# Reordered row maxima, paired transposed products and a chunked last product in a graph-network kernel

## What was changed

The first row maximum of group 2 moves in front of the step that prepares group 1's next candidate, with ScalarE's order to match: exponential first, then all four evaluations. In group 1 and 2, `mixed` of the first tile moves ahead of an evaluation. In step two's last group, the four tiles are turned one after the other, and two products of 256 columns (`mix_pair`), with the node features as the stationary operand, give the transposed result directly; the row scaling moves to VectorE, and four final transposes and ScalarE's scalings go. The Sqrt table is loaded ahead. The norm's bias is added to the residual between the two steps, and no longer in each of the four `residual` calls. In the last product, the last four tiles are worked off chunk by chunk, and the result of a chunk is turned back behind the products of the next one.

```diff
 HEAD = 2
+BEHIND = 4
...
-            return 0 if u % 2 and (g == NG - 2 or st == 0 and g == NG - 1) else N
+            return 0 if u % 2 and g >= NG - 2 else N
...
-            return (u % 2) * CH if st and g == NG - 1 else turned_half(st, g, u)
+            return turned_half(st, g, u)
+        def turned_at(st, g, u):
+            if st and g == NG - 1 and u >= 2:
+                return e_at(st, g, u - 2)
+            return atT[:, (st * NB + g * GRP + u) % 2, :]
+        PAIR = 2 * P
         flags, flagT = small(32), small(32)
...
                 elif at < 2 * GRP + 2:
-                    sp.wait_ge(sg("ax"), 2 * NB - 1 + at - 2 * GRP)
+                    sp.wait_ge(sg("ax"), 2 * NB - 2)
                 elif at < 2 * GRP + 5:
...
                 elif at < NB - 1:
-                    sp.wait_ge(sg("xa_out"), 2 * NB)
+                    sp.wait_ge(sg("z_end"), 1)
                 if j >= 4:
...
                     act.wait_ge(sg("a_turned"), n + 1)
-                    if n >= 2:
+                    if n >= 2 and not (st and g == NG - 1 and u >= 2):
                         act.wait_ge(sg("ax"), n - 1)
                     o = turned_half(st, g, u)
-                    nc.scalar.activation(atT[:, n % 2, :], ps[:, o:o + N], ACT.Copy).then_inc(sg("at_out"), 1)
+                    nc.scalar.activation(turned_at(st, g, u), ps[:, o:o + N], ACT.Copy).then_inc(sg("at_out"), 1)
...
                             evaluate_early(1, 0, u)
-                        evaluate_early(1, 1, 0)
                         exps(2, 0)
-                        evaluate_early(1, 1, 1)
-                        evaluate_early(1, 1, 2)
+                        for u in range(GRP):
+                            evaluate_early(1, 1, u)
                         exps(2, 1)
-                        evaluate_early(1, 1, 3)
                         continue
...
                     exps(g + 1, 2)
+                    mixed(g - 1, 0)
                     evaluate(g, EVALS - 1)
-                    mixed(g - 1, 0)
                     exps(g + 1, 3)
...
                     copy(zx2, ps[:, N:N + DONE], "zxa2")
-                    turned(NG - 1, 0)
-                    turned(NG - 1, 1)
-                    mixed(NG - 1, 0)
+                    nc.scalar.activation(act_relu[:, 0:1], negmax[:, 0, 0:1], ACT.Sqrt, scale=0.0)
+                    for u in range(GRP):
+                        turned(NG - 1, u)
                     scaled(zb, zb, range(FRONT), "ln5", ACT.Identity)
-                    turned(NG - 1, 2)
-                    mixed(NG - 1, 1)
-                    turned(NG - 1, 3)
-                    mixed(NG - 1, 2)
+                    act.wait_ge(sg("ax"), 2 * NB)
+                    nc.scalar.activation(tail[:, DONE:N].rearrange("p (i c) -> p i c", i=2),
+                                         blocks(ps[:, N:N + 2 * CH], 2)[:, :, 0:PAIR],
+                                         ACT.Copy).then_inc(sg("x_end_out"), 1)
                     scaled(xb, pa, range(FRONT), "ln6", ACT.Relu)
-                    mixed(NG - 1, 3)
                     continue
...
                     mixed(NG - 1, u)
-                if st == 0:
-                    copy(tail[:, DONE:N], ps[:, 0:CH], "x_rest")
-                    copy(qT[:, DONE:N], ps[:, N:N + CH], "q_rest")
-                    copy(kT[:, DONE:N], ps[:, N + CH:N + 2 * CH], "k_rest")
-            copy(tail[:, DONE:N], ps[:, 0:CH], "x_end")
+                copy(tail[:, DONE:N], ps[:, 0:CH], "x_rest")
+                copy(qT[:, DONE:N], ps[:, N:N + CH], "q_rest")
+                copy(kT[:, DONE:N], ps[:, N + CH:N + 2 * CH], "k_rest")
             for c in range(3):
...
                     if st and g == NG - 1:
-                        if u:
-                            pe.wait_ge(sg("at_out"), n)
+                        if u >= 2:
+                            pe.wait_ge(sg("at_out"), n - 1)
                     elif g >= NG - 2 and u >= 2:
...
                     pe.wait_ge(sg("at_out"), n + 1)
-                    if st and g == NG - 1 and u >= 2:
-                        pe.wait_ge(sg("xa_out"), n - 1)
                     o = mixed_at(st, g, u)
...
                     mm.then_inc(sg("ax"), 1)
+                def mix_pair(i, both):
+                    pe.wait_ge(sg("at_out"), st * NB + NB - GRP + 3 + i)
+                    o = N + i * CH
+                    for j in range(NB):
+                        mm = nc.tensor.matmul(ps[:, o:o + PAIR], xa[:, j, :], both[:, :, j * P:(j + 1) * P],
+                                              start=(j == 0), stop=(j == NB - 1))
+                    mm.then_inc(sg("ax"), 2)
...
                     pe.wait_ge(sg("zxa2_out"), 1)
-                turn_a(NG - 1, 0)
-                for u in range(GRP):
-                    if u + 1 < GRP:
-                        turn_a(NG - 1, u + 1)
-                    mix_a(NG - 1, u)
-                pe.wait_ge(sg("xa_out"), NB * (st + 1))
-                if st == 0:
+                if st:
+                    for u in range(GRP):
+                        turn_a(NG - 1, u)
+                    mix_pair(0, atT)
+                    mix_pair(1, arena[:, 0:2 * N].rearrange("p (s n) -> p s n", s=2))
+                else:
+                    turn_a(NG - 1, 0)
+                    for u in range(GRP):
+                        if u + 1 < GRP:
+                            turn_a(NG - 1, u + 1)
+                        mix_a(NG - 1, u)
+                    pe.wait_ge(sg("xa_out"), NB)
                     projections(NB - GRP, N - DONE, N, N + CH, "_rest")
-            for b in range(FRONT, NB):
-                mm = nc.tensor.transpose(ps[:, (b - FRONT) * P:(b - FRONT + 1) * P], pa[:, b, :], ident[:, :])
-            mm.then_inc(sg("x_end"), 1)
             for c in range(3):
...
                 pe.wait_ge(sg(f"last_in{j % 4}"), 16 * (j // 4 + 1))
+                if j >= NB - BEHIND:
+                    continue
                 for c in range(NCH):
-                    mm = nc.tensor.matmul(ps[:, N + c * CH:N + (c + 1) * CH], zb[:, j, :],
-                                          dist[:, last_at[j], c * CH:(c + 1) * CH], start=(j == 0), stop=(j == NB - 1))
-                    if j == NB - 1:
-                        mm.then_inc(sg("x4T"), 1)
-            for c in range(NCH):
+                    nc.tensor.matmul(ps[:, N + c * CH:N + (c + 1) * CH], zb[:, j, :],
+                                     dist[:, last_at[j], c * CH:(c + 1) * CH], start=(j == 0), stop=False)
+            def turn_out(c):
                 pe.wait_ge(sg("x4T_out"), c + 1)
...
                 mm.then_inc(sg("prod6"), 1)
+            for c in range(NCH):
+                for j in range(NB - BEHIND, NB):
+                    mm = nc.tensor.matmul(ps[:, N + c * CH:N + (c + 1) * CH], zb[:, j, :],
+                                          dist[:, last_at[j], c * CH:(c + 1) * CH], start=False, stop=(j == NB - 1))
+                mm.then_inc(sg("x4T"), 1)
+                if c:
+                    turn_out(c - 1)
+            turn_out(NCH - 1)
...
                     ins.then_inc(sg("top8"), 1)
+                if g == 0:
+                    row_max(st, 2, 0)
                 ahead_too = g + 1 < NG
...
                     aim(st, pn, 1)
-                if g + 2 < NG:
+                if 0 < g < NG - 2:
                     row_max(st, g + 2, 0)
...
             for st in range(STEPS):
+                if st:
+                    v.tensor_tensor(xb[:, :, :], xb[:, :, :], along(lnb, D), ALU.add)
                 row_max(st, 0, 0)
...
                 step(v.tensor_tensor(zb[:, some, :], zb[:, some, :], along(lng, D, blk), ALU.mult))
-                step(v.tensor_tensor(zb[:, some, :], zb[:, some, :], along(lnb, D, blk), ALU.add))
                 step(v.tensor_tensor(xb[:, some, :], xb[:, some, :], zb[:, some, :], ALU.add))
...
             dve.wait_ge(sg("zxa_end"), 1)
-            step(v.tensor_tensor(zb[:, end, :], zb[:, end, :], blocks(ps[:, 0:CH], 4), ALU.add))
+            for u in range(GRP):
+                v.scalar_tensor_tensor(out=zb[:, FRONT + u, :], in0=ps[:, u * P:(u + 1) * P],
+                                       scalar=asum[:, (NG - 1) % 2, u:u + 1], in1=zb[:, FRONT + u, :], op0=ALU.mult,
+                                       op1=ALU.add)
+            dve.drain()
             tell(v.memset(marker[0][:, :], 0.0), "z_end")
```

## What the kernel has to compute

```python
def _top_p_attention(X, W1, W2, W3):
    q, k = X @ W1.T @ W2.T, X @ W3.T
    probs = softmax(q @ k.T)                         # 2048 x 2048
    # of each row the largest probabilities are kept, until they reach TOP_P = 0.9
    A = probs * mask
    return A / jnp.maximum(A.sum(-1, keepdims=True), 1e-12)

def _L2_gnn_ref(X, S, ...):
    R = S + eye; R = R / R.sum(-1, keepdims=True)
    Z, Xf, Xa = 0, X, X
    for n in range(2):
        A = _top_p_attention(Xa, W1, W2, W3)
        Xf, Xa = R @ Xf, A @ Xa
        Z = Z + Xf @ U1[n].T + Xa @ U2[n].T
    h = X + Z
    return (h - mean(h)) / sqrt(var(h) + 1e-5) * ln_g + ln_b

def _L3_gnn_ref(z, dist_matrix, W, B):
    msg = z @ W + B
    weights = where(dist_matrix < 1, exp(-2 * (1 / dist_matrix - 1) ** 2), 0)
    return weights @ msg
```

## Where the time went without the edit

| | before |
|---|---|
| median of three executions | 1283.2 us |
| the profiled execution, its own time / its span | 1280.46 / 1278.3 us |
| busy: PE / DVE / ACT | 857.8 / 954.4 / 637.8 us |
| share of the chain that ended last: DVE / PE / ACT | 46% / 27% / 14% |
| mean granted TensorE clock | 0.841 |

### Its profile

The page is one execution under the profiler, slowest core; times in us unless marked ns, Lnnn a source line. Parts: engine busy times, 40 slices in busy tenths (PEclk is TensorE's granted clock), DMA queues, the critical chain, the costliest instruction groups (busy, mean ns, idle before and its releaser), DMA issues.

```text
span 1278.3 us, 11842 instructions
## 1 busy us (share of the span) xinstructions
PE 857.8 (67%) x3816; PEld 530.5 (42%) x3816; DVE 954.4 (75%) x2081; ACT 637.8 (50%) x728; POOL 40.0 (3%) x57
## 2 busy tenths in 40 slices
PE   3789767938998599976205756658521564765898
PEld 1233355415343344433003646646200353664743
DVE  6899997065768676577998989892798999989420
ACT  5500011024775576546477878723647687862610
POOL 0000000002810000000000000000000000000000
PEclk9989999976999699988557787889755788677899
DMA  8765100066011212120000000000000000120701
GB/s 321 309 248 201 56 0 34 0 273 254 1 66 66 82 79 87 66 113 19 0 0 1 1 1 1 1 1 5 0 1 0 1 1 1 67 99 34 291 5 33
DMA packets 18831, 90.08 MB, mean 70 GB/s; under 512 B 2544, under 2 KB 7888, under 8 KB 8400
## 3 DMA queue, kind: packets, MB, share of 16 engines
q1 hardware_dynamic: 18768, 89.34, 18.1%
HBM read 71.51 MB, written 17.83 MB: 70 GB/s over the span
## 4 chain that ended last, share of the span: by engine, by line
DVE 46%; PE 27%; ACT 14%; issue 6%; DMA 3%; DVEq 3%; SPq 0%; ACTq 0%
DVE matrix_parts L1476 5%; DVE matrix_parts L1594 5%; PE ps L881 4%; PE ps L1067 4%; DVE matrix_parts L1583 4%; ACT matrix_parts L566 3%; PE ps L690 3%; DVE matrix_parts L1373 3%; DVE s L1223 3%; ACT matrix_parts L564 3%; PE ps L947 3%; PE ps L916 2%; PE ps L937 2%; DVE matrix_parts L1227 2%; DVE matrix_parts L1691 2%
## 5 line engine op out<-in xcount | busy, mean ns | idle before, releaser
L916 PE MATMUL ps<-s 64*128 64x512 f32 x256 | 88.4, 826 | 157.3 <-ACT matrix_parts L537 114.2
L423 ACT ACTIVATE arena<-ps 128x512 f32<-128x512 f32 (+3 forms) x24 | 22.5, 952 | 188.2 <-PE ps L731 91.4
L564 ACT ACTIVATE matrix_parts<-matrix_parts 128x2048 f16<-128x2048 f32 x50 | 99.9, 1997 | 32.3 <-DVE matrix_parts L1650 18.9
L916 PEld LDWEIGHTS ps<-s 64*128 64x128 f32 x256 | 29.5, 247 | 202.3 <-ACT matrix_parts L537 130.3
L1373 DVE TENSOR_REDUCE matrix_parts<-ps 128x1 f32<-128x2048 f32 x32 | 73.1, 2288 | 48.0 <-PE ps L916 47.9
L937 PE MATMUL ps<-ident,matrix_parts 128*128 128x128 f32 x416 | 66.0, 328 | 56.9 <-DVE matrix_parts L1691 26.4
L690 PE MATMUL ps<-matrix_parts,s 128*128 (+1 forms) x372 | 87.9, 394 | 18.6 <-DVE matrix_parts L1227 13.7
L566 ACT ACTIVATE matrix_parts<-matrix_parts 128x2048 f16<-128x2048 f32 x50 | 99.4, 1989 | 0.0
L537 ACT ACTIVATE matrix_parts<-ps,matrix_parts 128x2048 f32<-128x2048 f32 x26 | 51.1, 1964 | 92.8 <-DVE matrix_parts L1373 85.5
L947 PE MATMUL ps<-pb,matrix_parts 128*128 128x128 f32 x512 | 76.6, 322 | 30.0 <-ACT matrix_parts L546 30.0
L947 PE MATMUL ps<-pa,matrix_parts 128*128 128x128 f32 x512 | 75.1, 318 | 30.0 <-ACT matrix_parts L546 30.0
(11 more groups left out here) (331 smaller groups left out, 1719.1 us busy)
## 6 DMA issues: line engine op xcount, KB each, us to landing
arena<-in_adj SPq DMA_DIRECT2D x26, 1024.0 KB, 4.9
matrix_parts<-in_adjT SPq DMA_DIRECT2D x16, 1024.0 KB, 7.2
matrix_parts<-layer_weights SPq DMA_DIRECT2D x16, 1024.0 KB, 4.8
layer_weights<-arena SPq DMA_DIRECT2D x12, 1024.0 KB, 3.8
layer_weights<-zb SPq DMA_DIRECT2D x4, 1024.0 KB, 3.8
zb<-in_adj SPq DMA_DIRECT2D x3, 1024.0 KB, 8.2
s<-in_adj SPq DMA_DIRECT2D x3, 1024.0 KB, 8.6
arena<-in_W SPq DMA_DIRECT2D x1, 1024.0 KB, 4.9
```

The costliest lines, as they stand in the source:

```text
L564: nc.scalar.activation(unread_relu, e, ACT.Relu, scale=-1.0, bias=t, accum_out=act_relu[:, u:u + 1]).then_inc(sg("act_sums"), 1)
L916: mm = nc.tensor.matmul(ps[:, o:o + CH], qT[rows, (g * GRP + u) * P:(g * GRP + u + 1) * P], kT[rows, c * CH:(c + 1) * CH], start=True, sto ...
```

## On the chip

The edit saved 0.51% of the run time.

| | before | after |
|---|---|---|
| median of ten executions | 1282.89 us | 1276.72 us |
| ratio, with its 95% interval | | 0.9949 [0.9934, 0.9964] |
| the profiled execution, own time / span | 1280.46 / 1278.3 us | 1280.11 / 1278.0 us |
| mean granted TensorE clock in it | 0.841 | 0.831 |

What follows compares the result with a forecast made beforehand. VectorE was taken to bound the attention; between last group and last product TensorE and ScalarE in turn set the end, then TensorE alone. Terms of 5 + 4.5 + 1.5 = 11 us gave 1272 us, range 1264 to 1279.

Steps and rivals of the forecast that it cites:

- the sum of 11 us: Whole kernel: 5 us from the attention, 4.5 from step two's end and 1.5 from the kernel's end, giving 1272 us.
- the largest term of the sum, 5 us: Attention, group 0 of each step: the earlier row maximum and ScalarE's order save 2.5 us per step, 5 for both.
- this part 4.5 us: Step two's end: pairs end near 1198, scalings near 1204, product starts near 1210.5 instead of 1215.23, saving 4.5 us.
- its way to a slower kernel: Gap after the pairs: idle TensorE falls to half clock, costing 4 us; later evaluations cost VectorE 5 us per step: 1286 us.
- The first link: Group 0: tile (2,0)'s exponential runs in ScalarE's idle time, which removes VectorE's 3.65 us idle before the maximum at 672.85.
- this return at 1 to 2 us per step: Group 0: evaluations follow a later candidate, tile (2,1)'s exponential comes behind them; next group's maximum may wait 1 to 2 us.
- The end of the kernel, 1.5 us expected: After the last product: three of four additions and stores would overlap the product, saving 1.5 us.
- the table load at most half of 1.28 us: Step two's end: the 1.28 us table load already hides behind the statistics, so half of it at most is won.
- That bound: Step two's end: after the pairs, VectorE's layer norm bounds the scalings, losing 0.7 us of bias per chunk; end near 1204.

## Looking back

### Why the prediction was right or wrong

The change made the kernel 6.2 us faster (1282.9 to 1276.7 us, ratio 0.9949 [0.9934, 0.9964]). The forecast was 1272 us in a range of 1264 to 1279: the side and the range hold, the sum of 11 us was nearly twice what came. The range held because it was wide: the largest term of the sum, 5 us, came to nothing that the runs can show.

**The main cause of the gain is the end of step two.** There the last four tiles are turned in a row and mixed in two products of 256 columns, which give the transposed result directly, and the row scaling moves to VectorE. With this part alone (the bias and the table load moved too) the kernel took 1278.4 us, ratio 0.9961 [0.9945, 0.9977]. Most of the time is won in TensorE's waits. Before, it idled 2.06 and 3.74 us for ScalarE's copies of turned tiles, the second of which came only behind twelve scalings; now it idles 0.32 us, and the mixing ends 7.0 us earlier, counted from the first instruction that masks the last group. Of these 7.0 us the scalings of the last layer norm get 3.2, because before they had begun ahead of the end of the last mix.

The forecast gave this part 4.5 us: pairs that end near 1198, scalings near 1204, product 4.5 us earlier. Counted as above, the pairs end 0.7 us later than it said (26.5 us; the forecast's 1198 is 25.8), and so do the scalings (32.4 against 31.8). The stretch to the last product as a whole is 3.7 us shorter in the profiled execution. TensorE's clock took more than the 0.8 us that this falls short of the forecast: the 24 instructions of the messages (the products that follow the scalings, ahead of the last product) ran in 4.37 us at a granted clock of 0.63, between the 1.2 and the 2.4 GHz level, after TensorE had idled 2.93 us and then worked mostly in bursts of 0.66 us between waits for the scalings. In the kernel before they had taken 3.25 us. Products that nobody reads, added into these gaps, brought the messages to 2.84 us at a granted clock of 1.00, and 2.8 of the 6.9 us between scalings and product went. The forecast named this gap only as its way to a slower kernel, and gave nothing for it in the sum. The Trainium skill, "TensorE: Matmul & The Clock Gate", Part 1, says that "the default state is throttled, and activity releases the throttle"; by that rule, filling the gap with work of no use shortens the work behind it, and the run agrees (4.37 us became 2.84).

**The step that failed is the first term: "I expect 2.5 us per step, 5 us for both"**, for taking group 2's first row maximum ahead of the preparation of group 1's candidate, which ends an idle time of VectorE of 3.65 us in step one (4.0 in step two). The order alone took 1283.2 us, ratio 1.0005 [0.9989, 1.0021]; the whole change without it took 1276.8 us, the same as with it. The first link held: the idle time went, and the masking behind it came 3.5 us earlier. What was mis-sized is what remains of it: 2.5 us per step were expected, and nothing is left at the end of the attention that can be told from the spread of single traces. In step one the next group's first maximum came 1.5 us earlier, since ScalarE's four evaluations of 4 us and one exponential, without a break, now end later than VectorE; putting the exponential ahead of the last evaluation only moved the wait (0.48 and 1.54 us became 2.27 and 0), and left the time at 1276.7. The forecast had this return at 1 to 2 us per step, and with the order alone it measured 2.1 and 1.4. It had no term for the rest: TensorE came to some of the logits at a lower clock than before. Sixteen instructions took 6.68 instead of 5.43 us at the start of step two (granted clock 0.55 instead of 0.68), eight took 3.78 instead of 1.99 in its group 1 (0.50 instead of 1.00). With these, 0.65 of the 7.1 us won in the two steps (3.5 and 3.6) were left at the last group, in the trace of the order alone; with only the last product changed, the same stretch came out 0.75 us shorter than before. The second place is not peculiar to the moved maximum. The whole change without it met the half clock there as well (3.79 us behind 3.46 us of idle time): each kernel that came there about 2 us early lost most of that time again, whatever had brought it there. With products added ahead of this place, the eight instructions took 1.99 us and the whole attention became 2.05 us shorter.

**The end of the kernel, 1.5 us expected.** In the last product the chunks end one after the other, and three of the four additions and stores overlap the product. It gave 0.9 us, the same in every trace: the stretch from the product's first instruction to the end is 62.2 instead of 63.1 us. The term left out that two rows of transposes, 0.9 us together, now lie inside the product; they come back out of the gain, which is 1.8 us behind the product's end.

**The table load and the bias.** The forecast had the scalings bound by VectorE's layer norm once the pairs end early, gave the table load at most half of 1.28 us, and nothing to the bias between the steps. That bound is not the one that the traces show. In the whole change VectorE's last statistic is done at 1201.62 us, the second pair at 1202.98, and only then does ScalarE copy the pairs' result and take the square root, at 1203.51; VectorE idles 2.12 us, and 1.8 to 2.0 us in the four other traces with the pairs. So the scalings wait for the pairs. Load and bias were not run alone. Worked out from these rows, as an estimate: a load behind the last copy of a turned tile (1191.08) would delay the statistics by 0.9 us, and the bias of three chunks by 2.2 us (a chunk takes 2.24 us from start to start instead of 2.96), against 1.9 us of slack. Moving the load alone is then worth nothing, moving the bias alone 0.3 us, both together 1.2 us. The Trainium skill, "ScalarE: Activation LUTs", What ACT_TABLE_LOAD costs, has about 1283 ns for the load; the traces of before and after agree, with 1.28 us.

**What stays open.** At the start of step two VectorE waited 3.81 us for these sixteen instructions in all four kernels with the new order, and 2.0 to 2.5 us in the four without it. What in the order does that is not shown: both halves of PSUM hold logits there, so that no unread product could be written, and it was not tried. The move of `mixed` ahead of an evaluation was run only together with other parts; no stretch of a trace shows a gain by it. The stretch at the end of step two took 43.0 or 45.3 us with the old code, by where the clock stood (sixteen of its transposes took 1.94 us in the faster case and 3.65 in the slower), so the pairs' own worth is known only to lie between 3.7 and some 8 us in single traces; the timed runs say 5.0 us, with an interval of 3.0 to 7.1 (0.9961 [0.9945, 0.9977] of 1283.95).

### What to carry to other kernels

An idle time that is taken away is worth what is left of it at the next place where two engines meet: follow it there, engine by engine, and add up the other engine's unbroken work behind the moved one, before giving it a place in the sum. Where a chain passes through short bursts of TensorE behind gaps, read the granted clock of each burst, since making the work ahead of it faster may lengthen the gap and halve the clock. If PSUM and the stationary operand allow it, a few useless products in such a gap are cheap to try: here eight of them, in two gaps, were worth 4.9 us, nearly as much as the whole change.

### What the runs showed of the hardware that was not expected

- The same code in the same kernel ran at different granted clocks by small shifts of what came before. Eight logits instructions took 1.99 us behind 1.46 to 1.75 us of idle time (three kernels), and 3.38 to 3.79 us behind 3.43 to 3.49 us (four kernels).
- A product that ends sooner can cost time. The mix ahead of these logits took 5.47 us in the kernel before and 3.84 us with the new order; the logits began 2.2 us earlier, counted from the first row maximum, but took 1.8 us longer.
- The turn of two tiles one behind the other, at 1179.01 us of the whole change, took 6.15 us for 32 instructions behind 12.77 us of idle time, at a granted clock of 0.59, and 5.4 us at 0.67 in the run with added products; the next 16 in the whole change took 1.91 us at 1.00.
